# A six-stage decoder on eight cores: one step list per engine, scores over all 128 rows, the exponential from the score bank, and three groups of cross attention added up in PSUM

## What was changed

Each engine now walks a list of its own (ORDERS), in which the letters a to l name the twelve units; dependences are carried by semaphores as before. S multiplies all 128 rows of qkT with a key tile of its own group, so GpSimd builds one tile for each group where one served two; the masks hold the scale. R writes the negated maximum, M is gone, and X reads the score bank, one head at a time, with the maximum as bias. In cross attention PV of three groups adds up in one bank, each group in a slot of its own beside zeros in the values, and PO, its copy and the normalisation come once for three groups (eight groups take three turns). The second product of Q is gone: VectorE reads the other half of the rotated rows from the first one, in two pieces of 32 rows. Normalisation and statistics are cut into steps of their own.

```diff
+CROSS_SLOTS = 3
...
-START = ("warm0 xT warm1 qk qkT angles v S0 R0 M0 sines >xT X0 S1 R1 M1 >qk")
-SCHEDULE = [
-
-    "X1 PT0 >qkT S2 R2 M2 PV0 X2 PT1 S3 R3 M3 >S0 PO0 PV1 X3 >R0 PT2 >M0 >X0 >S1 PO1 >R1 PV2 PT3 >v PO2 >M1 "
-    "PV3",
-
-    "X1 PT0 <PO3 S2 <oT0 R2 >kx M2 PV0 <y <stats X2 <var <xn PT1 >kT S3 R3 >v M3 >xT PO0 PV1 X3 PT2 >q PO1 PV2 "
...
-def order_of(phases):
-
-    units = [(ph, s) for ph in phases for s in range(NB)]
-    order = []
-    for u, line in [(0, START)] + list(enumerate(SCHEDULE)):
-        for name in line.split():
-            shift = {"<": -1, ">": 1}.get(name[0], 0)
-            ph, s = units[u + shift]
-            order.append((ph, s, name.lstrip("<>")))
-    return order
...
+UNITS = "abcdefghijkl"
...
+ORDERS = {
+    "PE": (
+        "a.xT a.warm0 a.warm1 a.qk a.qkT a.v a.S0 b.xT b.qk a.S1 a.PT0 a.S2 a.PT1 a.PT2 b.qkT a.S3 a.PT3 a.PT4 "
+        "a.PV0 a.PV1 a.PO0 b.v b.S0 a.PO1 a.PT5 a.PT6 c.kx b.S1 a.PT7 a.PV2 a.PV3 a.PO2 b.PT0 a.PO3 c.kT b.PT1 "
+        "a.oT0 a.y c.v f.ru3 b.PV0 b.PT2 b.S2 b.S3 c.xT b.PT3 b.PO0 c.q b.PT4 b.PT5 b.PV1 b.PV2 c.qT b.PT6 b.PO1 "
...
+    "DVE": (
+        "g.xT a.qk a.angles a.v a.R0 a.R1 a.sines b.qk a.R2 a.R3 a.rec0 b.v a.rec1 j.xT a.o0 a.o1 b.R0 c.kx a.rec2 "
+        "a.o2 a.rec3 a.o3 b.R1 a.y a.stats a.aggr a.var a.xn b.R2 b.R3 c.q b.rec0 b.o0 b.rec1 b.o1 c.R0 b.rec2 c.R1 "
+        "d.kx b.o2 c.R2 b.rec3 b.o3 c.R3 i.xT c.R4 b.y b.stats b.aggr c.R5 b.var b.xn c.rec0 c.R6 c.o0 d.q c.R7 "
...
+def steps_of(engine):
+
+    return [(UNITS.index(token[0]), token[2:]) for token in ORDERS[engine].split()]
+
+
+def walk(engine, phases, steps):
+
+    for unit, name in steps_of(engine):
+        ph, s = phases[unit // NB], unit % NB
+        word = name.rstrip("0123456789")
+        if name == word:
+            steps[ph.index][word](s)
+        else:
+            steps[ph.index][word](s, int(name[len(word):]))
 
 
 def bc(ap, axis, n):
...
+        self.together = CROSS_SLOTS if kind == "cross" else 1
+        self.turns = -(-self.groups // self.together)
...
                     if g == 0:
                         pe.wait_ge(prep_sb, PREPS)
                         pe.wait_ge(sem["cT_sb"], ph.at("cT_sb", s))
-
-                        pe.wait_ge(sem["z_ready"], ph.at("z_ready", s, -2))
                     else:
                         pe.wait_ge(sem["q_abs"], ph.at("q_abs", s, g - 1))
-                        pe.wait_ge(sem["q_read"], ph.at("q_read", s, 2 * g - 1))
+                        pe.wait_ge(sem["q_read"], ph.at("q_read", s, 3 * g - 1))
                     for j in range(HG):
                         mm = pe.matmul(front[:, j * T:(j + 1) * T], w_cat[:, HG * g + j, 0:128], qcT[:, s, :],
                                        start=True, stop=True)
                     mm.then_inc(sem["q_ps"], 1)
-                    for j in range(HG):
-                        mm = pe.matmul(back[64:128, j * T:(j + 1) * T], w_cat[:, HG * g + j, 96:160], qcT[:, s, :],
-                                       start=True, stop=True)
-                    mm.then_inc(sem["qswap_ps"], 1)
 
                 def S(s, g, ph=ph):
 
...
-                    if ph.at("s_sub", s, g - 2) > 0:
-                        pe.wait_ge(sem["s_sub"], ph.at("s_sub", s, g - 2))
+                    if ph.at("p_exp", s, HG * (g - 2) + HG - 1) > 0:
+                        pe.wait_ge(sem["p_exp"], ph.at("p_exp", s, HG * (g - 2) + HG - 1))
                     if ph.kind == "latent":
                         pe.wait_ge(sem["q_rot"], ph.at("q_rot", s, g))
                     else:
                         pe.wait_ge(sem["qkT_sb"], ph.at("qkT_sb", s))
-                        pe.wait_ge(sem["k_diag"], ph.at("k_diag", s, g // 2))
+                        pe.wait_ge(sem["k_diag"], ph.at("k_diag", s, g))
                     if ph.causal:
                         if g == 0 and s == 0 and ph.index == 0:
                             pe.wait_ge(masks_in, 16 * len(MASK_TILES))
@@ -551,28 +557,29 @@
                             mm = pe.matmul(sbank[:, j * T:(j + 1) * T], qT[s][:, HG * g + j, :], kT[:, s, :],
                                            start=False, stop=(j == HG - 1))
                     else:
-                        rows = slice(g % 2 * 64, g % 2 * 64 + 64)
-                        keys = kdiag[rows, s, HG * (g // 2):HG * (g // 2 + 1), :]
-                        mm = pe.matmul(sbank[:, :], qkT[rows, s, g * 2 // ph.groups, :],
-                                       keys.rearrange("p h t -> p (h t)"), start=not ph.causal, stop=True)
+                        mm = pe.matmul(sbank[:, :], qkT[:, s, g * 2 // ph.groups, :],
+                                       kdiag[:, s, HG * g:HG * (g + 1), :].rearrange("p h t -> p (h t)"),
+                                       start=not ph.causal, stop=True)
                     mm.then_inc(sem["s_ps"], 1)
 
-                def PT(s, g, ph=ph):
-                    pe.wait_ge(sem["p_exp"], ph.at("p_exp", s, g))
-                    for j in range(HG):
-                        if j % 2 == 0 and ph.at("pT_sb", s, 2 * g - 2 + j // 2) > 0:
-                            pe.wait_ge(sem["pT_sb"], ph.at("pT_sb", s, 2 * g - 2 + j // 2))
-                        mm = pe.transpose(pT_bank[j // 2][:, j % 2 * T:(j % 2 + 1) * T], probs[:, g % 2, j, :],
+                def PT(s, k, ph=ph):
+                    g, half = divmod(k, 2)
+                    if ph.at("pT_sb", s, k - 2) > 0:
+                        pe.wait_ge(sem["pT_sb"], ph.at("pT_sb", s, k - 2))
+                    for j in (2 * half, 2 * half + 1):
+                        pe.wait_ge(sem["p_exp"], ph.at("p_exp", s, HG * g + j))
+                        mm = pe.transpose(pT_bank[half][:, j % 2 * T:(j % 2 + 1) * T], probs[:, g % 2, j, :],
                                           ident[:, :])
-                        if j % 2:
-                            mm.then_inc(sem["pT_ps"], 1)
+                    mm.then_inc(sem["pT_ps"], 1)
 
                 def PV(s, g, ph=ph):
                     if g == 0:
                         name = "c_sb" if ph.kind == "latent" else "v_sb"
                         pe.wait_ge(sem[name], ph.at(name, s))
-                    if ph.at("o_norm", s, g - 2) > 0:
-                        pe.wait_ge(sem["o_norm"], ph.at("o_norm", s, g - 2))
+                    turn, slot = divmod(g, ph.together)
+                    own = pv_bank[(ph.turns * s + turn) % 2]
+                    if slot == 0 and ph.at("o_norm", s, turn - 2) > 0:
+                        pe.wait_ge(sem["o_norm"], ph.at("o_norm", s, turn - 2))
                     if ph.kind == "latent" and s == 0 and g == 1:
 
                         pe.wait_ge(wsum, 1)
@@ -581,19 +588,26 @@
                             pe.wait_ge(sem["pT_sb"], ph.at("pT_sb", s, 2 * g + j // 2))
                         h = HG * g + j
                         if ph.kind == "latent":
-                            mm = pe.matmul(pv_bank[g % 2][:, j * PVW:(j + 1) * PVW], probsT[:, g % 2, j, :],
+                            mm = pe.matmul(own[:, j * PVW:(j + 1) * PVW], probsT[:, g % 2, j, :],
                                            v_lat[:, s, :], start=True, stop=True)
+                        elif ph.kind == "self":
+                            step = SELF_D + 1
+                            mm = pe.matmul(own[OVW * j:OVW * (j + 1), 0:T],
+                                           v_self[:, s, h * step:h * step + OVW], probsT[:, g % 2, j, :],
+                                           start=True, stop=True)
                         else:
 
-                            v, step = (v_self, SELF_D + 1) if ph.kind == "self" else (v_cross, CROSS_D + 1)
-                            mm = pe.matmul(pv_bank[g % 2][OVW * j:OVW * (j + 1), 0:T],
-                                           v[:, s, h * step:h * step + OVW], probsT[:, g % 2, j, :],
-                                           start=True, stop=True)
+                            at = HEAD_0 + HEAD_W * h - SLOT_W * slot
+                            mm = pe.matmul(own[OVW * j:OVW * (j + 1), 0:T],
+                                           v_cross[:, s, at:at + OVW], probsT[:, g % 2, j, :],
+                                           start=(slot == 0), stop=(g == ph.groups_of(turn)[-1]),
+                                           skip_group_check=True)
                     mm.then_inc(sem["pv_ps"], 1)
 
-                def PO(s, g, ph=ph):
-                    pe.wait_ge(sem["ov_sb"], ph.at("ov_sb", s, g))
-                    pe.transpose(pv_bank[g % 2][:, T:2 * T], ov_sb[:, g % 2, :], ident[:, :]).then_inc(sem["po_ps"], 1)
+                def PO(s, turn, ph=ph):
+                    own = (ph.turns * s + turn) % 2
+                    pe.wait_ge(sem["ov_sb"], ph.at("ov_sb", s, turn))
+                    pe.transpose(pv_bank[own][:, T:2 * T], ov_sb[:, own, :], ident[:, :]).then_inc(sem["po_ps"], 1)
 
                 def oT_step(s, r, ph=ph):
```

(199 more changed lines are left out.)

38 lines of the change are left out of this document (14 added, 24 removed), and 72 rows, old and new, of tables (ORDERS, SCHEDULE).

## The computation

```python
# self attention, causal; heads of 16
scores = jnp.einsum("bqhd,bkhd->bhqk", Q, K)
scores = jnp.where(causal[None, None], scores, -jnp.inf)
attn = jax.nn.softmax(scores.astype(jnp.float32), axis=-1).astype(X.dtype)
out = jnp.einsum("bhqk,bkhd->bqhd", attn, V).reshape(B, S, D)
return out @ Wo.T + bo
# cross attention; 32 heads of 8
q = apply_axial_rope(q, pos_map)
k = apply_axial_rope(k, ctx_pos_map)
logits = jnp.einsum('bqhd,bkhd->bhqk', q, k) * scale
w = jax.nn.softmax(logits, axis=-1)
attn = jnp.einsum('bhqk,bkhd->bqhd', w, v)
# latent attention: a part of each head without rotation, and a rotated part
q_pe = _apply_rope(q_pe, cos, sin)
q = jnp.concatenate([q_nope, q_pe], axis=-1)
k = jnp.concatenate([k_nope, k_rope], axis=-1)
scores = jnp.einsum('bqhd,bkhd->bhqk', q, k) * scale
```

## The kernel as it stood

| | |
|---|---|
| time, median of 3 runs | 262.73 us (261.81 to 273.62) |
| time of the profiled execution, its span | 260.89 us, 258.8 us |
| granted TensorE clock of that core, mean of the span | 0.958 |
| idle before PE in 0 to 20 us (20.00 less 13.49 busy) | 6.5 us |
| the same in 110 to 135 us (adapter stage) | 4.1 us |
| the same in 215 to 259 us (end of cross attention, gated MLP) | 14.9 us |

### Profiler output for the unedited kernel

How to read it: one execution, slowest core, us unless ns; L and a number is a source line. 1 busy time by engine, 2 the same in 40 slices (tenths; PEclk the granted TensorE clock), 3 DMA queues, 4 the chain that set the end, 5 groups by cost and what they waited for, 6 DMA issues and landing times.

```text
span 258.8 us, 4321 instructions; the slowest of 8 cores (254.4 to 258.8 us)
## 1 busy us (share of the span) xinstructions
PE 226.4 (87%) x1448; PEld 146.2 (57%) x1448; DVE 174.7 (68%) x452; ACT 121.7 (47%) x289; POOL 65.8 (25%) x89
## 2 busy tenths in 40 slices
PE   7669999999999998978899879989999999975562
PEld 7224445465644547957788778978656445442131
DVE  0193667568666872684388756788796886778983
ACT  2044455446465675477333135242354466564350
POOL 3040407316200000240365032357313700011001
PEclk9795999999999999999999999999999999999767
DMA  4789999200040008500000000000003100000001
GB/s 96 193 196 333 327 303 255 84 3 0 0 165 0 4 0 280 210 0 0 3 1 4 0 0 3 0 0 3 0 0 127 61 0 3 0 0 3 1 0 41
DMA packets 9365, 17.43 MB, mean 67 GB/s; under 512 B 4256, under 2 KB 6560, under 8 KB 8320
## 3 DMA queue, kind: packets, MB, share of 16 engines
q1 hardware_dynamic: 9344, 17.16, 21.4%
HBM read 16.89 MB, written 0.26 MB: 66 GB/s over the span
## 4 chain that ended last, share of the span: by engine, by line
PE 65%; DVE 15%; issue 7%; ACT 4%; POOL 4%; DMA 2%; SPq 0%; POOLq 0%; DVEq 0%; ACTq 0%
PE bank L556 15%; PE bank L565 8%; PE bank L589 6%; PE bank L729 3%; PE bank L634 3%; PE bank L521 3%; PE bank L525 3%; PE bank L464 3%; PE bank L596 3%; DMA w_self<-in_self_qkv 2%; PE bank L694 2%; POOL kdiag L1358 2%; PE bank L652 2%; PE bank L584 1%; PE bank L647 1%
## 5 line engine op out<-in xcount | busy, mean ns | idle before, releaser
L1059 DVE TENSOR_REDUCE row_max<-bank 128x4 f32<-128x512 f32 x48 | 33.0, 688 | 18.9 <-PE bank L556 17.5
L556 PE MATMUL bank<-kdiag,qkT 64*128 64x512 f32 x80 | 44.7, 652 | 0.3 <-issue 0.2
L842 ACT ACTIVATE probs<-shifted 128x512 f32<-128x512 f32 x48 | 30.3, 632 | 24.7 <-DVE shifted L1067 24.2
L1067 DVE TENSOR_TENSOR shifted<-bank,row_max 128x512 f32<-128x512 f32 x48 | 33.2, 691 | 4.2
L851 ACT COPY probsT<-bank 128x256 f32<-128x256 f32 x96 | 30.6, 370 | 7.0 <-PE bank L565 6.2
L1373 POOL TENSOR_TENSOR rs<-var,minus_half 128x1 f32<-128x1 f32 x12 | 6.6, 547 | 98.4 <-DVE var L1127 98.4
L565 PE MATMUL bank<-ident,probs 128*128 128x128 f32 x192 | 31.1, 285 | 0.0
L565 PEld LDWEIGHTS bank<-ident,probs 128*128 128x128 f32 x192 | 21.5, 143 | 8.5 <-issue 7.2
L859 ACT COPY ov_sb<-bank 128x128 f32<-128x128 f32 x40 | 10.6, 266 | 20.3 <-PE bank L589 19.5
L1358 POOL TENSOR_TENSOR kdiag<-qkT,cross_mask 128x512 f32<-128x512 f32 x16 | 17.2, 1105 | 3.1 <-ACT qkT L810 3.1
L589 PE MATMUL bank<-probsT,v_cross 128*32 128x128 f32 x256 | 15.3, 284 | 2.0 <-ACT probsT L851 1.7
(11 more groups left out here) (205 smaller groups left out, 430.2 us busy)
## 6 DMA issues: line engine op xcount, KB each, us to landing
raw<-in_lat_o SPq DMA_DIRECT2D x1, 2048.0 KB, 19.0
w_lora_w<-in_lora_w SPq DMA_DIRECT2D x1, 1280.0 KB, 20.8
raw<-in_lat_kv SPq DMA_DIRECT2D x1, 1024.0 KB, 9.5
w_lora_w<-in_lat_q SPq DMA_DIRECT2D x1, 1024.0 KB, 12.4
w_lora_w<-in_lora_w SPq DMA_DIRECT2D x1, 1024.0 KB, 4.8
raw<-in_bit_gate SPq DMA_DIRECT2D x1, 1024.0 KB, 7.2
raw<-in_bit_val SPq DMA_DIRECT2D x1, 1024.0 KB, 9.7
raw<-in_bit_out SPq DMA_DIRECT2D x1, 1024.0 KB, 12.0
```

Source lines behind the costliest of these rows:

```text
L556: mm = pe.matmul(sbank[:, :], qkT[rows, s, g * 2 // ph.groups, :], keys.rearrange("p h t -> p (h t)"), start=not ph.causal, stop=True)
L842: nc.scalar.activation(probs[:, g % 2, :, :], shifted[:, g % 2, :, :], ACT.Exp, scale=float(ph.scale)).then_inc(sem["p_exp"], 1)
L1059: V.tensor_reduce(row_max[:, g % 2, :], s_bank[g % 2][:, :].rearrange("p (h t) -> p h t", h=HG), AX_X, ALU.max).then_inc(sem["row_max"], 1)
L1067: V.tensor_tensor(shifted[:, g % 2, :, :], s_bank[g % 2][:, :].rearrange("p (h t) -> p h t", h=HG), bc(row_max[:, g % 2, :], 2, T), ALU.su ...
```

## Measured

The edit cost 2.8% of the run time.

The changed kernel takes 269.49 us (median, 269.2 to 270.03) against 262.28 us: ratio 1.0283, interval 1.0249 to 1.0318. It is slower by 2.8%.

What follows compares the result with a forecast made beforehand. The prediction took TensorE to set the pace, busy 226.4 of 258.8 us. It summed 262.7 - 11 (removed work) - 6 (separate lists) = 245.7 us and predicted 245.5 us, with 8 chances in 10 for 236 to 256.

Steps and rivals of the forecast that it cites:

- the separate lists gain 6 us: On TensorE, separate lists let it take other work where it stood behind a dependence; 6 us of its 32 us idle counted.
- The step on GpSimd: GpSimd builds 20 more diagonal key tiles, claimed to be off the path while they run ahead.
- 14.8 us removed, 11 us of it counted off the path: On TensorE, swapped latent rotation (8.7 us) and 20 head-output transposes (6.1 us) go; 11 of 14.8 us leave the path.
- No price for the scores over 128 rows: On TensorE, scores still stream 512 columns, now over 128 rows; no price expected.
- The exponential, estimated at 51 us: On ScalarE, 48 exponentials of 0.632 us become 192 of 128 columns at 0.266 us: 51 us for 30.3.
- the predicted 137 us: ScalarE's sum, 121.7 + 20.8 for exponentials - 5.3 for 20 copies saved, claimed to stay below TensorE.
- The forecast way to the other side: Scores wait for a bank held until four exponentials end: 0.44 us for 48 groups, 21 us, giving 266 us.
- VectorE's work: VectorE loses the shift, 33.2 us, and gains eight rotation pieces, 5.5 us at 0.691 us each; not the bottleneck.
- the two terms: The gains subtracted from the time before: 11 us for removed TensorE work and 6 us for the separate lists.
- The miss of the sign: Whole kernel: faster by over 2% was given 0.91, within 2% 0.06, slower by over 2% 0.03.

## Afterwards

### Why the prediction was wrong

**The main cause of the measured outcome.** The kernel became slower because VectorE's own list begins with a step that only waits, for the last of the latent attention's weights. VectorE is served in the order of its list, so its first addition started at 44.27 us instead of 11.54 us, and TensorE stood for 34.4 us behind it. With that one word taken out, and nothing else changed, the kernel took 236.74 us, 32.75 us less than the 269.49 us of the changed kernel and 9.5% under the kernel before. The same wait put into the kernel before made it 35.6 us slower (297.31 for 261.73 us; its lowest execution was 32.6 us slower). Both directions agree, so this is shown.

**The step that failed: the separate lists gain 6 us.** The prediction treated the lists as free of new waits. It took it that they only let an engine pass by a dependence, and did not read their first words: VectorE's list starts with g.xT, in the diff shown above, and that step (constants in the code) waits, for the first sequence of every sublayer but self attention, for the sublayer's weights. The old profile had the price: the rotation weights were issued at 30.6 us, behind 4 MB of raw latent weights, and landed 14.1 us later, so at about 45 us, where the page's row of DMA (slices of 6.5 us) ends its first busy stretch. Both lines are of the kernel before:

```profile
DMA  4789999200040008500000000000003100000001
...
w_cat<-in_lat_rope SPq DMA_DIRECT2D x1, 768.0 KB, 14.1
```

The effect of the lists was of both signs and much larger than 6 us: the head wait cost 32.75 us, and the lists without it were worth 39.6 us against the new arithmetic in the old order (276.34 to 236.74 us), or 22 us once that order had some of GpSimd's tiles moved later (258.85 us).

The Trainium skill, page "PSUM — Partial Sum Buffer", section "Engine vs sequencer instructions", says that the queues of ScalarE, VectorE and GpSimdE are strict FIFO. The trace agrees: no VectorE instruction ran in the 44.27 us, although its next work, the angle tables, needed only the positions, a transfer of 2 KB with 5.6 us to landing.

**The step on GpSimd: twenty more key tiles stay off the path while they run ahead.** This depends on the order. In the old order they were on it: eight tiles of 1.1 us ran in one piece ahead of the sum of rotated queries and of the reciprocal root, and with part of them moved later the time fell from 276.34 to 258.85 us. In the separate lists they stay off it: GpSimd has 0% of the chain, with and without the head wait.

**TensorE's work: 14.8 us removed, 11 us of it counted off the path.** The removed work was sized right: the swapped product of 8.7 us is gone, and the transposes of head outputs fell from 12.1 to 5.9 us. What it brings on the path was not: in the old order, with GpSimd's tiles moved later, the changed arithmetic took 258.85 us for 260.69 us, about 2 us less and not 11. In the separate lists without the head wait TensorE was busy 199.6 us for 226.4, 26.8 us less. In the old order the same instructions were busy 208.3 us, at the same mean clock of the slowest core (0.949). So 8.7 us of the 26.8 come from the order. I take them for overlap of matmuls that a denser order closes up, which no run shows.

**No price for the scores over 128 rows: right.** One such matmul instruction takes 0.611 us on average, where the 64-row one took 0.652 us, for the same 512 columns. The difference is no gain of the 128 rows: the same product took 0.651 us in the old order, at a mean clock of 0.92. The Trainium skill, page "TensorE: Matmul & The Clock Gate", section "Step-by-step: what each phase is for", says that a matmul's throughput goes by the number of columns fed in. The trace agrees in so far as twice the rows cost nothing for the same 512 columns (0.611 us for 0.652).

**The exponential, estimated at 51 us.** Its busy time was 57.8 us, 0.30 us for one head, where I had taken a copy's 0.266 us of the same shape. One instruction lasts longer than the copy, 0.384 us on average, but neighbours overlap: a row of eight took 2.18 us, 0.27 us for each.

```profile
81.17 2.18 ACT L854 ACTIVATE probs<-bank,row_max 128x128 f32<-128x128 f32 x8 [1.24 <-DVE row_max L1071]
```

The Trainium skill, page "ScalarE: Activation LUTs", section "Rules for kernel authors", budgets about 0.3 us for each ACTIVATE with a pointer bias and 0.83 ns for each element, an estimate of 0.41 us here. The measured duration of 0.384 us is near it; the time that each one takes in such a row, 0.27 us, is well under it, and the measurement decides. ScalarE's sum of 139.0 us came close to the predicted 137 us, in part by luck: the exponentials were 6.8 us over their estimate, the copies of the transposed probabilities rose from 30.6 to 35.7 us, which the sum did not have, and the rest of ScalarE's work with the overlap between groups came out about 10 us lower. ScalarE stayed below TensorE.

**The forecast way to the other side did not happen.** I had named the score bank, held until four exponentials are done, with 21 us and a time of 266 us. The additional work for each group was there, 0.57 us by busy time (57.8 less 30.3 us, for 48 groups) for the 0.44 us that I gave it, but the scores hardly waited for it: in the changed kernel TensorE's weight loads for them waited 1.0 us in the whole span for exponentials.

```profile
L560 PEld LDWEIGHTS bank<-kdiag,qkT 128*128 128x128 f32 x80 | 13.0, 194 | 3.6 <-issue 2.1 <-ACT probs L854 1.0
```

So the measured 269.49 us lies near 266 for another reason, the wait at the head of the list. VectorE's work was foreseen well: the eight additional rotation pieces cost 5.5 us (16 of 0.693 us for 8), and its busy time fell to 142.1 us, where 174.7 less 33.2 and plus 5.5 gives 147.0.

Without the wait the kernel's 236.74 us is 8.8 us under the predicted 245.5 us (the sum as written gives 245.7). That it comes so near is partly luck: of the two terms the arithmetic alone brought 2 us for 11, and the new order 22 us for 6. The miss of the sign comes from the wait alone.

### What to carry to other kernels

When one shared order is split into a list for each engine, read every list from its head for steps that only wait: on an engine served in order, a step without work is not free, and it takes the time of the latest thing it waits for. Compare the first start of each engine with the kernel before, and take the largest single wait before any group's busy time. After a change of arithmetic place the grown work anew: here the same arithmetic took 276.3, 258.9 or 236.7 us by the order alone.

### What the runs showed that was not expected

- The later start reaches the end in full or more: 33.1 us of start for 32.75 us in the changed kernel, 30.9 us for 32.6 to 35.6 us in the kernel before, although the weight transfers went on meanwhile. By the pages' DMA rows these transfers end at about 45 to 47 us with and without the wait.
- TensorE's granted clock was 0.58 in 10 to 44 us, in which it was busy 0.58 us, 0.61 in 44 to 60 us, in which it was busy 12.7 us, and 1.00 from 60 to 110 us. By these stretches the mean of the slowest core, 0.89, comes from the idle start and the 16 us behind it; it looks like a throttled kernel and is not one. What the low clock of those 16 us costs is open: from VectorE's first start to the end the slowest core takes 223.6 us with the wait and 223.6 us without it, core 0 takes 223.2 and 219.3 us.
- An exponential of 128x128 with a bias from a tile lasts 0.384 us, but a row of eight took 2.18 us, 0.27 us for each. For a group of four heads that is 1.20 us of busy time (57.8 us for 48 groups), where one of 128x512 took 0.632 us. A mean duration times a count (192 of 0.384 us, 73.7 us) overstates the busy time of an engine whose instructions overlap.
